# Routing half of the tokens inside the second attention layer, and a down projection on split operands

**Profiler page.** How to read it: one execution, slowest core, us unless ns; L and a number is a source line. 1 busy time by engine, 2 the same in 40 slices (tenths; PEclk the granted TensorE clock), 3 DMA queues, 4 the chain that set the end, 5 groups by cost and what they waited for, 6 DMA issues and landing times.

```text
span 660.5 us, 12786 instructions
## 1 busy us (share of the span) xinstructions
PE 503.5 (76%) x4820; PEld 398.5 (60%) x4820; DVE 434.4 (66%) x865; ACT 281.3 (43%) x563; POOL 211.9 (32%) x165
## 2 busy tenths in 40 slices
PE   0259788987443888999766797089999999999950
PEld 0237566765332666767545364078888888888830
DVE  3997999998568699999428802055666656656600
ACT  4335565656354455564352111034444444445420
POOL 2000000000000000000000777506777877788881
PEclk9988999999966899999995799579999999999995
DMA  8999900000000000000004332356987779779523
GB/s 303 267 239 230 241 6 2 2 2 1 1 0 1 2 1 2 2 2 1 2 1 160 113 113 108 121 179 197 212 230 195 191 208 208 201 187 213 115 24 67
DMA packets 56719, 71.87 MB, mean 109 GB/s; under 512 B 11778, under 2 KB 45037, under 8 KB 56545
## 3 DMA queue, kind: packets, MB, share of 16 engines
q1 hardware_dynamic: 40272, 57.35, 30.0%
q0 software_dynamic: 16400, 13.87, 11.6%
HBM read 42.09 MB, written 37.04 MB: 120 GB/s over the span
## 4 chain that ended last, share of the span: by engine, by line
PE 40%; DVE 28%; POOL 12%; issue 11%; ACT 4%; DMA 2%; POOLq 1%; SPq 0%; DVEq 0%; ACTq 0%
PE S L920 11%; DVE negmax L1138 9%; POOL xe_rows L358 6%; PE PJ L933 6%; PE S L699 3%; DVE both L1006 3%; DVE fwd L994 3%; PE PJ L649 3%; PE S L730 3%; PE TB L905 3%; POOL odd_out L369 3%; POOL out L369 3%; PE S L717 3%; PE PJ L692 2%; PE S L734 2%
## 5 line engine op out<-in xcount | busy, mean ns | idle before, releaser
L920 PE MATMUL S<-xgT,wgu_s 128*128 128x384 f32 x576 | 109.7, 343 | 1.4 <-DVE hidden_f L1411 1.4
L358 POOL DMA_INDIRECT xe_rows<-x_tok,slot_i x48 | 47.7, 994 | 194.9 <-ACT x_tok L588 180.6
L920 PEld LDWEIGHTS S<-xgT,wgu_s 128*128 128x128 f32 x576 | 100.4, 191 | 1.9 <-issue 1.9
L369 POOL DMA_INDIRECT out<-sig,y_token x48 | 79.4, 1653 | 45.5 <-ACT sig L623 30.1
L369 POOL DMA_INDIRECT odd_out<-sig,y_token x48 | 78.2, 1628 | 19.1 <-issue 16.1
L933 PE MATMUL PJ<-x8m,hidden_f 128*128 128x256 f32 (+1 forms) x256 | 72.0, 391 | 1.4 <-ACT sig L623 1.4
L1138 DVE TENSOR_REDUCE negmax<-S 128x4 f32<-128x512 f32 x64 | 58.2, 952 | 21.2 <-PE S L699 21.2
L447 ACT ACTIVATE prob<-S 128x1536 f32<-128x1536 f32 x32 | 46.5, 1452 | 52.2 <-PE S L699 51.6
L1406 DVE TENSOR_TENSOR hidden_f<-ek,S 128x384 f32<-128x384 f32 x32 | 17.7, 554 | 59.6 <-ACT ek L606 59.6
L730 PE MATMUL S<-q_sb,k_sb 32*128 32x128 f32 (+1 forms) x512 | 36.4, 354 | 24.7 <-DVE negmax L1138 24.7
L933 PEld LDWEIGHTS PJ<-x8m,hidden_f 128*128 128x128 f32 (+1 forms) x256 | 45.0, 187 | 15.7 <-issue 12.4
(11 more groups left out here) (182 smaller groups left out, 983.5 us busy)
## 6 DMA issues: line engine op xcount, KB each, us to landing
xe_rows<-x8m SPq DMA_DIRECT2D x4, 3468.0 KB, 38.7
ratio<-xe_rows SPq DMA_DIRECT2D x32, 433.5 KB, 4.2
ek<-in_wgu SPq DMA_DIRECT2D x32, 384.0 KB, 4.6
x8m<-in_wd SPq DMA_DIRECT2D x32, 256.0 KB, 3.1
x<-in_x SPq DMA_DIRECT2D x1, 1024.0 KB, 7.0
odd_out<-x8m SPq DMA_DIRECT2D x1, 1024.0 KB, 27.8
out<-side SPq DMA_DIRECT2D x8, 128.0 KB, 5.0
out<-odd_out POOLq DMA_DIRECT2D x1, 1024.0 KB, 8.0
```

Of the source, the lines that this page charges most:

```text
L358: eng.indirect_dma_start(xe_rows, bass.IndirectOffsetOnAxis(slot_i[:, t, k:k + 1], 0), x_tok[:, t, :], None, bounds_check=ROWS - 1, oob_is ...
L369: eng.indirect_dma_start((out, odd_out)[j % 2], bass.IndirectOffsetOnAxis(y_token[:, j, t:t + 1], 0), ye_sb[:, j % 2, t, :], None, bounds_ ...
L920: ins = eng.matmul(S[:, m, 0:CAP], fast(wgu_s[:, j % 2, a, k, m * P:(m + 1) * P]), fast(xgT[:, j % 2, b, k, :]), start=n == 0, stop=n == N ...
```

**Old kernel.**

| what | value |
|---|---|
| median of 3 executions | 662.6 us |
| the profiled execution: own time, span | 662.36 us, 660.5 us |
| busy in the span: TensorE, VectorE, ScalarE, GpSimd | 503.5, 434.4, 281.3, 211.9 us |
| granted TensorE clock, 340 to 370 us | mostly half |
| granted TensorE clock, 450 to 600 us | full |
| busy in the window 500 to 550 us: TensorE, VectorE, ScalarE, GpSimd | 50.00, 31.71, 23.28, 38.88 us |
| share of the chain that ended last: TensorE, VectorE, GpSimd | 40%, 28%, 12% |

**Reference program.**

```python
scores = softmax(x2d @ wg_router.T)                      # 1024 tokens, 32 experts
topk_w, topk_idx = top_k(scores, 6)
topk_w = topk_w / (sum(topk_w) + 1e-20)
pos = cumsum(one_hot(topk_idx.reshape(-1))) - 1          # place of each choice in its expert
C = 2 * (T * 6 // 32)                                    # capacity, 384 rows
xe[e, pos] = x2d[token]                                  # where pos < C
g, u = xe[e] @ w_gate[e], xe[e] @ w_up[e]                # 256 -> 176
ye = (silu(g) * u) @ w_down[e]                           # 176 -> 256
y = sum over the 6 choices of ye[e, pos] * topk_w
out = x + y + (silu(x2d @ ws_gate) * (x2d @ ws_up)) @ ws_down
```

**Change tried.**

1. In the attention of layer 1, batches 0 and 1 are conditioned, routed and placed while batches 2 and 3 go through attention. Logits, token transposes and places of these two use the bank `TB[:, 0]`, in which the attention turns its row maxima, so that the two wait for each other. GpSimd's order of stores is as before. `x_tok` no longer shares memory with the early buffers; layer 0's projection weights lie in it instead.
2. After the attention, logits of batches 2 and 3 are each followed by one of the six shared-expert products; places of both come after them.
3. The down projection takes a split hidden row block and split weights: five products of 256 columns for each of three row tiles, instead of two, and the wait of the next load of the down weights moves to the split. ScalarE makes the high halves, VectorE the rests.
4. A few semaphores are merged.

```diff
@@ attention of layer 1, TensorE
+                        if L and b >= B - 2 and u == 1:
+                            eng.wait_ge(sem("moe_in"), 112)
+                            logits(b - B + 2)
+                        if L and b >= B - 2 and u == 2:
+                            turn_tokens((b - B + 2) * GT)
+                            turn_tokens((b - B + 2) * GT + 1)
+                        if L and (b, u) == (B - 1, 0):
+                            places(0)
                 pv(L, B * QUADS - 1)
+                if L:
+                    places(1)
                 y_mm(L, B - 1)
@@ neg_mm (the row maxima turned)
+                if L and v in (QUADS * (B - 2) + 3, QUADS * (B - 1) + 3):
+                    eng.wait_ge(sem("logit_made"), v // QUADS - B + 3)
+                if L and v == QUADS * (B - 1):
+                    eng.wait_ge(sem("x_tok_made"), GT)
+                if L and v == QUADS * (B - 1) + 2:
+                    eng.wait_ge(sem("placing"), 1)
@@ attention of layer 1, VectorE
+                        if L and b >= B - 2 and u == 0:
+                            condition(1, b - B + 2)
+                        if L and b >= B - 2 and u == 1:
+                            subtract_max(b - B + 2)
+                        if L and b >= B - 2 and u == 3:
+                            choose(b - B + 2)
+                        if L and (b, u) == (B - 1, 0):
+                            place_group(0)
...
+                    scale_o(1, B - 1, 1)
+                    place_group(1)
+                    residual(1, B - 1)
+                    condition(1, 2)
+                    condition(1, 3)
+                    subtract_max(2)
+                    choose(2)
+                    subtract_max(3)
+                    choose(3)
+                    place_group(2)
+                    place_group(3)
@@ attention of layer 1, ScalarE
+                        if L and b >= B - 2 and u == 3:
+                            for t in range(GT):
+                                row_out((b - B + 2) * GT + t)
...
+                        if L and (b, u) in ((B - 3, 3), (B - 2, 3)):
+                            sigmoid_x(1, b - B + 3)
+                            eng.preload_act_table_set("natural_log_exp_and_others")
+                        if L and b >= B - 2 and u == 2:
+                            score_exp(b - B + 2)
@@ behind the attention, TensorE
-            logits(0)
-            for q in range(1, GROUPS):
+            for q in range(EARLY, GROUPS):
                 logits(q)
-                places(q - 1)
-            shared_in(0)
-            places(GROUPS - 1)
-            shared_in(1)
+                for t in range(q * GT, (q + 1) * GT):
+                    turn_tokens(t)
+                shared_in(q - EARLY)
+            places(2)
+            places(3)
             shared_in(2)
@@ down, TensorE
-                for part in range(2):
-                    for t in range(CT):
-                        rows = slice(0, P) if part == 0 else (slice(0, FH), slice(FH, P), slice(0, FH))[t]
-                        ins = eng.matmul((PJ, OB, PJ)[t][:, t // 2 * C:(t // 2 + 1) * C],
-                                         hidden_f[rows, j % 2, part, t * P:(t + 1) * P], wd[rows, j % RINGE, part, :],
-                                         start=part == 0 and t < 2, stop=part == 1, skip_group_check=True)
+                for t in range(CT):
+                    dst = PJ[:, t * C:(t + 1) * C] if t < 2 else OB[:, 0:C]
+                    n = 0
+                    for h, a, part in ((HI, HI, 0), (HI, LO, 0), (LO, HI, 0), (2, HI, 1), (2, LO, 1)):
+                        ins = eng.matmul(dst, fast(hidden_s[:, j % 2, h, t * P:(t + 1) * P]),
+                                         fast(wd_s[:, j % 2, a, part, :]), start=n == 0, stop=n == 4)
+                        n += 1
@@ expert loop, ScalarE (new)
+            def hidden_high(e, j, first):
+                if not (first and j < 2):
+                    eng.wait_ge(sem("down_mm"), e - 1)
+                eng.wait_ge(sem("h_made"), 2 * e + 1)
+                eng.activation(fast(hidden_s[:, j % 2, HI, :]), sil[:, j % 2, :], ACT.Copy).then_inc(sem("h_high"), 1)
+                eng.wait_ge(sem("h_made"), 2 * e + 2)
+                eng.activation(fast(hidden_s[FH:, j % 2, 2, :]), sg[FH:, j % 2, 0:CAP], ACT.Copy).then_inc(sem("h_high"), 1)
+
+            def down_weights_high(e, j, g):
+                eng.wait_ge(sem(f"wd_in{j}"), 16 * (g + 1))
+                if not (isinstance(e, int) and e < 2):
+                    eng.wait_ge(sem("down_mm"), e - 1)
+                eng.activation(fast(wd_s[:, j % 2, HI, :, :]), wd[:, j, :, :], ACT.Copy).then_inc(sem("wd_hi"), 1)
...
                     silu(e, j, first)
+                    hidden_high(e, j, first)
+                    if not (last and j == RINGE - 1):
+                        down_weights_high(e + 1, (j + 1) % RINGE, g + (j + 1) // RINGE)
@@ expert loop, VectorE (new)
+            def hidden_low(e, j):
+                eng.wait_ge(sem("h_high"), 2 * e + 1)
+                eng.tensor_tensor(fast(hidden_s[:, j % 2, LO, :]), sil[:, j % 2, :], hidden_s[:, j % 2, HI, :],
+                                  ALU.subtract).then_inc(sem("h_low"), 1)
+                eng.wait_ge(sem("h_high"), 2 * e + 2)
+                eng.tensor_tensor(fast(hidden_s[0:FH, j % 2, 2, :]), sg[FH:, j % 2, 0:CAP], hidden_s[FH:, j % 2, 2, :],
+                                  ALU.subtract).then_inc(sem("h_low"), 1)
+
+            def down_weights_low(e, j):
+                eng.wait_ge(sem("wd_hi"), e + 1)
+                eng.tensor_tensor(fast(wd_s[:, j % 2, LO, 0, :]), wd[:, j, 0, :], wd_s[:, j % 2, HI, 0, :], ALU.subtract)
+                eng.tensor_tensor(fast(wd_s[FH:, j % 2, LO, 1, :]), wd[FH:, j, 1, :], wd_s[FH:, j % 2, HI, 1, :],
+                                  ALU.subtract).then_inc(sem("wd_low"), 1)
...
                     hidden(e, j)
                     if not (last and j >= RINGE - 2):
                         weights_split(e + 2, (j + 2) % RINGE, g + (j + 2) // RINGE)
+                    hidden_low(e, j)
                     if not final:
+                        down_weights_low(e + 1, (j + 1) % RINGE)
                         send_to(e + 1, (j + 1) % RINGE, g + (j + 1) // RINGE)
```

More of the change, by code:

```diff
@@ L176, in build @@
         rden = sb_early("rden", [P, 2, NC, T])
[L177 to L180, removed]
+        w1 = [sb_early(f"{n}1", [P, NC, C]) for n in ("wq", "wk", "wv", "wo")]
         early.close()
@@ L203, in build @@
         x_low = over(prob, 0, NC, TOK)
-        chosen = over(prob, 0, NT, TOPK, E)
+        wq, wk, wv, wo = ((over(x_tok, i * NC * C, NC, C), w1[i]) for i in range(4))
         base = over(side, 0, NT, C)
@@ L229, in build, with chosen_at, logits_at, rows_at @@
         STEP8 = 2.0 ** -20
-        SCORING, PLACING = 13, 6
+        SCORING, PLACING, EARLY = 13, 6, 2
+        def chosen_at(lo, hi):
+            half = (x8, y8)[lo // (NT // 2)][:, :, :].rearrange("p c t -> p (c t)").bitcast(F32)
+            first = lo - lo % (NT // 2)
+            return half[:, (lo - first) * TOPK * E:(hi - first) * TOPK * E].rearrange("p (t k e) -> p t k e", k=TOPK, e=E)
+        def logits_at(t):
+            return TB[:, 0, t % GT * E:(t % GT + 1) * E] if t < EARLY * GT else PJ[:, t * E:(t + 1) * E]
+        def rows_at(t):
+            return TB[:, 0, t % GT * C:(t % GT + 1) * C] if t < EARLY * GT else TB[:, t % 2, 0:C]
+        def places_at(lo, hi):
+            at, first = (TB[:, 0, :], lo - lo % GT) if lo < EARLY * GT else (OB, 0)
+            return at[:, (lo - first) * E:(hi - first) * E]
         def settle(eng, who):
@@ L577, in _ @@
             attention(1)
-            for b in range(B):
+            for b in range(EARLY, B):
                 sigmoid_x(1, b)
[L582 to L585, removed]
+            for q in range(EARLY, GROUPS):
+                score_exp(q)
                 for t in range(q * GT, (q + 1) * GT):
-                    eng.wait_ge(sem("x_tok_mm"), t + 1)
-                    eng.activation(x_tok[:, t, 0:C], TB[:, t % 2, 0:C], ACT.Copy).then_inc(sem("x_tok_made"), 1)
+                    row_out(t)
             for n in range(TOK // 512 * FST):
@@ L765, in pv, with logits @@
                 ins.then_inc(sem(f"pv_{L}"), 1)
+            def logits(q):
+                eng.wait_ge(sem("c3_made"), q + 1)
+                if q < EARLY:
+                    eng.wait_ge(sem("neg_out_1"), QUADS * (q + 2) + 3)
+                if q == EARLY:
+                    eng.wait_ge(sem("x_res_1"), B)
+                if q > EARLY:
+                    eng.wait_ge(sem("logit_made"), q)
+                for t in range(q * GT, (q + 1) * GT):
+                    for k in range(NC):
+                        ins = eng.matmul(logits_at(t), c_all[:, k, t * P:(t + 1) * P], w_router[:, k, :],
+                                         start=k == 0, stop=k == NC - 1)
+                ins.then_inc(sem("logit_mm"), 1)
```

(91 more changed lines are left out.)

177 lines of the change are left out of this document (75 added, 102 removed).

**Effect.** The edit saved 4.2% of the run time.

The changed kernel takes 636.7 us (median of 4 executions, 634.23 to 637.68) against 662.7 for the kernel before (median of 4, 661.43 to 667.81): ratio 0.9576, 95% interval 0.9536 to 0.9616. It is faster by 4.2%. The forecast was 641 us. The time of an execution is about 2 us longer than its span.

A forecast was written before the change was run, and what follows sets the result against it. It took routing plus GpSimd's 48 indirect stores to bound the stretch behind the attention, and never-idle TensorE the expert loop. 662.6 - 16 (routing) - 5 (down) = 641 or 642 us; predicted 641, range 629 to 652.

The forecast's parts named there:

- 16 us for the routing: Between attention and expert loop: 31 us of stores taken away, about 5 given back, attention 10 longer; net about 16 us gained.
- 5 to 6 for the down projection: Expert loop: period falls from 6.29 to about 6.1 us; 32 experts give 6 us, less what the tail keeps; 5 in the sum.
- The stores of batches 0 and 1 leave the time behind the attention's own routing: Behind the attention: 24 stores leave, half into the attention, half beside the routing of batches 2 and 3; 31 us taken away.
- About 5 us of that come back: Behind the attention: batch 3's routing stands behind one shared-expert product, batch 2's placing behind it; about 5 us given back.
- The attention grows by 10 us: Layer 1's attention: lent row-maximum bank, some 15 us more on VectorE, two more pairs of ScalarE function switches; 10 us lost.
- Down needs 1.8 us of TensorE and TensorE 5.7 us for an expert: Expert loop: fifteen products of 256 columns take 1.8 us, so TensorE needs 5.7 us for an expert instead of 6.29.
- Others are in the way, and the period stops near 6.1: Expert loop: GpSimd's three adds take 6.0 us, VectorE 5.7 and gaps, guessed 6.1; the period falls to about 6.1 us.
- The way to the other side: VectorE's gaps bring the period to 6.7 us (13 lost), attention costs 32, not 10; time near 682 us; slower 0.05.

**Why the prediction was right.**

The change makes the kernel faster, 636.7 us against 662.7, for two reasons that add up. The larger: with the early routing alone the kernel takes 644.2 us (0.9677 of the kernel before, which took 665.9 us beside it). The 48 indirect stores start 27 us before the attention ends instead of 16.7 us after it. Twelve of them run inside the attention and twelve more while VectorE routes the last two batches, when GpSimd was idle before; the stretch between attention and expert loop fell from 86.9 to 54.3 us, and the attention pays 12.3 us for it. The smaller: with the new down projection alone it takes 656.0 us (ratio 0.9863), because an expert costs 6.08 us instead of 6.30 (6.01 in the changed kernel). Counted from the first residual of layer 1 to the end, the first saves 21.6 us, the second 6.3, and both together 28.3.

The forecast was 641 us, from 16 us for the routing and 5 to 6 for the down projection. Point by point:

- The stores of batches 0 and 1 leave the time behind the attention's own routing, half of them inside the attention, half while batches 2 and 3 are being routed: forecast 31 us, shown. From the start of the attention's last residual to that of the last store it was 77.7 us (345.7 to 423.4) and is 45.4 (361.6 to 407.0), 32.3 less. The first twelve ran from 334.5 us on and the next twelve from 361.60, as forecast. The prediction read the last store before at 422.14 us; that was the last but one, and 31 us are unchanged by it.
- About 5 us of that come back, because batch 3's logits stand behind a product of the shared expert and batch 2's places behind them: this step failed. The head shrank by 32.6 us, where 31 - 5 = 26 were forecast. In the chain VectorE goes from the last step of batch 2's choice (369.09 us) to the first of batch 3's (369.22 us) without a wait: the shared-expert product and the logits ran while VectorE was choosing for batch 2. The step counted an engine's order as a delay and didn't ask what the waiting engines did meanwhile. The routing up to batch 2's places is covered on GpSimd too, which is at work on batch 1's stores, but only just, and that is luck: the places are made at 376.60 us, a batch's first store starts 0.85 us after its places (360.75 to 361.60 for batch 1), and the queue is free for it at 377.47. With two sigmoids of the attention replaced by another function, the same shared-expert product took 5.13 us at a granted clock of 0.81, batch 2's first store came 1.25 us later than the queue was free, and the head took 55.5 us instead of 54.3.
- Behind the stores a new limit stands close. TensorE works on the shared expert until 412.9 us and the chain goes through it; the prediction didn't name it. The last store starts at 407.0 us, so both end at nearly the same time, and by this reading a further cut of the stores alone would gain little.
- The attention grows by 10 us: 12.3 measured (82.9 us against 70.6, and 82.9 again with the routing alone). Of these, 10.2 us lie between the residuals of batches 1 and 2. With two sigmoids and their four table loads replaced by a function already loaded, it was 80.3 us instead of 82.9. Of these 2.6 us 0.6 came ahead of batch 1's residual, and 2.0 behind it, where the granted clock was 0.96 (0.84 in the changed kernel, 0.97 in the last 30 us of the attention before). So the switches themselves and the lower clock are together 2.6 of the 12.3, and 9.7 remain at nearly the clock of before. For these the trace offers VectorE's choice for batch 0, 4.4 us on the chain ahead of the next row maxima, and the places and logits in the lent bank; that split was read, not tested. A load of a function table takes 1.28 us in the trace. On these loads, the Trainium skill's page "ScalarE: Activation LUTs", section "What ACT_TABLE_LOAD costs", gives about 1283 ns for a load, which the trace shows, and with a drain about 2.66 us for every switch. The trace doesn't agree with the drain: a load starts at 283.95 us, 0.02 after the instruction before it, it ends at 285.23, and the sigmoid begins at 285.24.
- Down needs 1.8 us of TensorE and TensorE 5.7 us for an expert: with VectorE and GpSimd both relieved it took 1.79 and 5.60 us. Before, down took 2.35 us in float32 products, 0.43 us for one of 128 rows. The Trainium skill, "FP8 and Floating Point Precision", section "TensorE Precision Notes", has true FP32 as four passes through the array; 4 x 256 columns at 2.4 GHz would by that be an estimated 0.427 us, and the trace agrees.
- Others are in the way, and the period stops near 6.1: measured 6.01, and the loop gave 9.0 us instead of 6. The prediction named both others, VectorE with 5.7 us of work and gaps to 6.1, and GpSimd's adds with 6.0; VectorE is busy 48.08 of 50 us, or 5.8 us for an expert, and an add takes GpSimd 2.03 us, or 6.1 for three. That VectorE holds the period was right for the kernel as it is: its chain is VectorE from end to end, and with a third of GpSimd's adds left out the period stayed at 6.09 us. But it wasn't VectorE alone. With the rests of the down weights left out VectorE had 11 us of 50 free, and the period stayed at 6.02 us, now with ScalarE waiting for adds to land (26.7 us in a window of 150, where it was 0.4). Only with both left out did it fall, to 5.62 us and the whole to 617.7 us.
- The way to the other side, a period of 6.7 us and 32 us lost in the attention, did not come.

The time came out 4 us below the forecast, and that it came so near is in part luck, as the misses have both signs. Between the two traces the head gave 6.6 us more than the sum had, and loop and tail together 3 (8.0 against 5); the attention took 2.3 more, and 3.6 us were lost ahead of the first residual of layer 1, before the early routing or the expert loop begins. For those 3.6 no edit is needed: the changed kernel has that residual at 278.7 us, and the same code up to there at 275.7 us with a third of the adds left out and at 276.2 with the weight rests left out too. The granted clock between 150 and 200 us was 0.80 in the first, 0.86 in the second and 0.83 in the third (0.86 in the profiled execution of the kernel before). Whether the change makes the later residual more frequent isn't shown: of the six kernels with the early routing four have it at 278.7 to 278.9 us, and neither of the two without. Whole times of one kernel go with the clock too, as in the changed one 637.68 us at a mean of 0.924 and 634.23 at 0.934, so stretches tell more than they do.

**What to carry to other kernels.**

When two engines are full, relieving either alone can measure nothing, as here; relieve both in one experiment before calling either harmless. Work moved into a stage that looked unsaturated is paid where it stands ahead of the step that the chain goes through, as VectorE's 4.4 us did here by the reading of the chain, and not by its sum. Before an order of instructions is priced as a delay, look what the waiting engine, and the one behind it, do in that time: here 5 us were covered by a choice on VectorE and, just, by twelve stores on GpSimd.

**What was not expected of the hardware.**

- VectorE's copy of 128 x 768 float32 to its rounded form took 568 ns on average in the loop of the kernel before and 714 ns in the changed one (746 with the new down projection alone, 753 with the rests of the down weights and a third of the adds both left out, 662 with the adds alone, 589 with the weight rests alone). The number of GpSimd's adds doesn't order these. In the changed kernel the period goes with it: 6.1 us for an expert near 510 us, where the copy takes 0.76 us, and 5.9 near 575 us, where it takes 0.57. ScalarE's copy of the hidden rows starts within 0.02 us of it in both places (505.99 against 505.97 us, 572.41 against 572.39), so that copy alone is not what tells them apart. The cause is open.
- GpSimd's accumulating adds took 1.71 us on average in the changed kernel's loop and 1.65 before, though their work is the same, and a plain indirect store of 128 rows 0.98 us, at 0.30 us of issue for each.
- TensorE's six transposes of an expert took 0.66 us on the chain with the weight rests and a third of the adds both left out, and 0.81 us before, though TensorE was busy 50.00 of 50 us in both. The cause is open.
